# Attention value products in two column halves, with a product for the row maxima between them

**Trace summary.** How to read it: one execution, slowest core, us unless ns; L and a number is a source line. 1 busy time by engine, 2 the same in 40 slices (tenths; PEclk the granted TensorE clock), 3 DMA queues, 4 the chain that set the end, 5 groups by cost and what they waited for, 6 DMA issues and landing times. The chain is left out here.

```text
span 1441.9 us, 24894 instructions
## 1 busy us (share of the span) xinstructions
PE 1216.9 (84%) x7952; PEld 633.7 (44%) x7952; DVE 1003.2 (70%) x2744; ACT 713.7 (49%) x1111; POOL 297.0 (21%) x430
## 2 busy tenths in 40 slices
PE   6648488846899999999999999999999999678476
PEld 5546233423434344444444444444444432447365
DVE  5747154536877888888888888888888870127465
ACT  2212355510165666666666666666666668322121
POOL 5748255540000000000000000000000000245667
PEclk9999788875588999999999999999999999995589
DMA  9266177785170071080080080080070000470264
GB/s 327 54 185 168 46 231 234 221 176 144 18 107 6 5 98 37 2 125 10 2 129 6 2 129 6 3 128 6 12 118 6 5 9 5 130 217 14 72 187 111
DMA packets 114301, 125.67 MB, mean 87 GB/s; under 512 B 50714, under 2 KB 85471, under 8 KB 109896
## 3 DMA queue, kind: packets, MB, share of 16 engines
q1 hardware_dynamic: 105320, 122.39, 37.2%
q0 software_dynamic: 8864, 1.81, 0.6%
HBM read 83.68 MB, written 69.25 MB: 106 GB/s over the span
## 5 line engine op out<-in xcount | busy, mean ns | idle before, releaser
L942 ACT ACTIVATE prob<-psum 128x1024 f32<-128x1024 f32 (+3 forms) x640 | 541.5, 896 | 278.8 <-PE psum L1124 157.8
L1413 DVE TENSOR_REDUCE pmax<-psum 128x1 f32<-128x512 f32 x768 | 488.9, 685 | 52.5 <-PE psum L1102 49.9
L1102 PE MATMUL psum<-ks,qs 48*128 48x512 f32 (+3 forms) x1280 | 462.3, 476 | 48.6 <-DMA ks<-k_d 25.6
L1102 PEld LDWEIGHTS psum<-ks,qs 48*128 48x128 f32 x1280 | 203.2, 194 | 364.2 <-DVE pmax L1413 197.8
L1124 PE MATMUL psum<-qs,ks 50*128 50x512 f32 (+3 forms) x1280 | 317.3, 403 | 12.4 <-ACT prob L942 9.7
L1145 PE MATMUL psum<-prob,vg 128*32 128x512 f32 (+3 forms) x2560 | 309.4, 557 | 0.0
L1415 DVE CUSTOM_DVE_ANT_0 unread_max<-psum,mask_q 128x128 bf16<-128x128 f32 (+3 forms) x512 | 230.7, 486 | 51.2 <-PE psum L1102 49.6
L829 POOL TENSOR_TENSOR mhl<-nmax,mhl 128x16 f32<-128x16 f32 x32 | 7.0, 218 | 869.2 <-DVE mhl L1425 869.2
L1124 PEld LDWEIGHTS psum<-qs,ks 50*128 50x128 f32 x1280 | 164.9, 190 | 41.5 <-ACT prob L942 34.8
L1131 PE MATMUL psum<-mask_k,ident_b 64*128 64x128 bf16 (+1 forms) x1024 | 95.1, 211 | 0.0
L893 ACT CAST xnT<-psum 128x256 fp32r<-128x256 f32 x78 | 29.1, 373 | 131.5 <-PE psum L1030 125.1
(11 more groups left out here) (133 smaller groups left out, 1080.5 us busy)
## 6 DMA issues: line engine op xcount, KB each, us to landing
xs<-xr_d SPq DMA_DIRECT2D x78, 256.5 KB
qs<-q_d SPq DMA_DIRECT2D x48, 256.0 KB, 9.0
ks<-k_d SPq DMA_DIRECT2D x48, 256.0 KB, 18.7
xt<-x_d SPq DMA_DIRECT2D x64, 128.0 KB, 3.5
v_d<-vt SPq DMA_DIRECT2D x32, 256.0 KB, 3.1
q_d<-part SPq DMA_DIRECT2D x32, 256.0 KB, 2.7
k_d<-part SPq DMA_DIRECT2D x32, 256.0 KB, 3.0
vg<-v_d SPq DMA_DIRECT2D x8, 1024.0 KB, 21.4
```

What stands on the lines that cost most here:

```text
L942: act.activation(prob[:, n % NPB, 2 * p:2 * p + 2, c0:BLK], psum[:, 2 * p:2 * p + 2, c0:BLK], ACT.Exp, scale=SCALE).then_inc(c_exp, 1)
L1102: pe.matmul(psum[:, shared_bank(slot), 0:width], qs[z][p0:p0 + ROWS, h // 2, q0:q0 + P], ks[z][p0:p0 + ROWS, h // 2, c * BLK:c * BLK + wid ...
L1413: dve.reduce_max(top, psum[:, shared_bank(slot), 0:width], AX_X).then_inc(c_mxread, 1)
```

**Starting point.**

- median of 3 runs: 1448.07 us (1444.69 to 1451.15)
- the profiled execution's own time: 1443.98 us
- its span in the profile: 1441.9 us
- TensorE matmuls busy: 1216.9 us (84%)
- VectorE busy: 1003.2 us (70%)
- ScalarE busy: 713.7 us (49%)
- L1145, value products: 2560 matmul records, 309.4 us, mean 557 ns
- L1102, products for the maxima: 1280 records, 462.3 us, mean 476 ns
- L1413, VectorE's reductions: 768 records, 488.9 us, mean 685 ns

**Task.**

```python
scores = jnp.einsum('bhqd,bhkd->bhqk', q, k) * scale
scores = jnp.where(causal[None, None], -jnp.inf, scores)
attn = jax.nn.softmax(scores, axis=-1)
out = jnp.einsum('bhqk,bhkd->bhqd', attn, v)
```

**Change tried.** The value products of a full-width quad that isn't the first of its block (j > 0 and 512 columns: 24 of a group's 40) become two events, columns 0 to 256 and 256 to 512. The quad's maxima are dealt out in about four quarters: ahead of the first scores, between the two scores, ahead of the first half, and between the halves. In the last step, in which few maxima are left, two or three fall to a quad, and none comes between the halves.

```diff
@@ plan_step
-        k1 = (len(due) + 1) // 2
-        k2 = k1 + (len(due) - k1 + 1) // 2
+        back = n - LAG
+        parts = ((0, BLK),)
+        if (n >= LAG or carried) and width_of(back) == BLK and QUADS[back % NQ][1] > 0:
+            parts = ((0, BLK // 2), (BLK // 2, BLK))
+        k1 = (len(due) + 1) // 2 if len(parts) == 1 else (len(due) + 2) // 4
+        k2 = k1 + ((len(due) - k1 + 1) // 2 if len(parts) == 1 else (len(due) - k1 + 1) // 3)
+        k3 = len(due) if len(parts) == 1 else k2 + (len(due) - k2 + 1) // 2
         order += due[:k1]
         if with_scores:
-            order += [("scores", n, 0), ("exp", n, 0)] + due[k1:k2] + [("scores", n, 1)] + due[k2:]
+            order += [("scores", n, 0), ("exp", n, 0)] + due[k1:k2] + [("scores", n, 1)] + due[k2:k3]
+        else:
+            order += due[k1:k3]
         order += turns
...
-            order.append(("pv", n - LAG))
+            for c, (c0, c1) in enumerate(parts):
+                if c == 1:
+                    order += due[k3:]
+                order.append(("pv", back, max(c0, first_column(*QUADS[back % NQ])), c1))
@@ sync_step
-                    elif e[0] == "pv" and e[1] == -1 and kind == "both":
+                    elif e[0] == "pv" and e[1] == -1 and kind == "both" and e[3] == BLK:
@@ tensor_step
-                        n = e[1]
+                        _, n, c0, c1 = e
                         i, j = QUADS[n % NQ]
-                        c0 = first_column(i, j)
...
                         for h in range(HG):
-                            last = pe.matmul(psum[h * VW:(h + 1) * VW, 6, c0:BLK],
-                                             at[:, j, h * VW:(h + 1) * VW], prob[:, n % NPB, h, c0:BLK],
+                            last = pe.matmul(psum[h * VW:(h + 1) * VW, 6, c0:c1],
+                                             at[:, j, h * VW:(h + 1) * VW], prob[:, n % NPB, h, c0:c1],
                                              start=(j == 0), stop=(j == TPB * i + TPB - 1), skip_group_check=True)
-                        last.then_inc(c_pv, 1)
+                        if c1 == BLK:
+                            last.then_inc(c_pv, 1)
```

**Outcome.** Run time went up by 4.0%.

The changed kernel took 1523.7 us, the median of 4 runs (1496.81 to 1543.97), beside 1448.8 us (1444.69 to 1451.15) for the kernel before: slower, by 5.2% of the medians and by a ratio of 1.0404 with a 95% interval of 1.0279 to 1.0529. The four, each with its mean granted clock, took 1496.81 us (0.873), 1516.88 (0.857), 1530.51 (0.844) and 1543.97 (0.836). The profiled execution is the fastest of them.

What follows compares the result with a forecast made beforehand. In attention TensorE (97.28 of 100 us busy) and VectorE (86.25) were taken to hold each other up. To 1448 us it added 17 for 168 quads and 4 for the last group, nearly 1469, taken as 1468; range 1438 to 1494.

Steps and rivals of the forecast that it cites:

- Together 1448 + 21: Whole kernel: old time plus 17 us for 168 quads and 4 us for the last group's 24, nearly 1469 us.
- The net per quad: Split attention quads with a maximum between halves: split priced at 0.35 us, at most 0.25 given back, net 0.10 us.
- A second start of the value products: On TensorE in each split quad: the part of a value product that doesn't shrink with width, paid again, 0.16 us.
- The give-back: In each quad, TensorE's standing while a weight load waits for VectorE to free a bank: at most 0.25 us returned.
- The last group: Its 24 split quads have no maxima to spare for the middle and pay about 0.16 us each, +4 us.
- The rival: Attention quads fall to VectorE's pace, four reductions, 2.51 us; 1415 us in all; chance 0.23 of over 0.5% faster.

**Why the prediction was wrong.**

It forecast slower, which held, at 1468 us with a range of 1438 to 1494; measured were 1523.7 us, and even the fastest run, 1496.8, lay outside.

*The main cause* of the measured outcome is TensorE's clock, for which the prediction had no term. In the changed kernel's trace the granted clock dropped to 0.50 (1.2 of 2.4 GHz) at 469 us and stayed there for 92 us, with TensorE busy 91.96 of 92 us; in the kernel before it stood at 1.00 in that place. That one stretch cost about 36 us: 28.8 us in the first group's last block (72.7 us for 43.9), 5.2 in the next block (14.4 for 9.2) and 2.0 in the one behind it (23.0 for 21.1), each beside the same block at the full clock. It is about two thirds of that run's 52.8 us. The other three runs have lower mean clocks, 0.857, 0.844 and 0.836, and longer spans, in proportion. With time at the half clock as twice (1 - mean clock) times the span, the fastest and the slowest run lie 126 us of half clock and 47.2 us of span apart, 0.37 us for each; taken back to the 285 us at half clock of the kernel before, about 18 us of the loss are left. So by this estimate 18 us or so are the split's own, and 35 to 82 us the clock's; in the fastest run 5.3 us of these lie ahead of the first split quad, and so aren't due to the change.

*The step that failed* is the sum itself, "Together 1448 + 21": a net cost per split quad, added to the old time. It prices every quad at the clock of the kernel before, 0.98 in its row from 700 to 800 us, and carries that to the changed order unasked; time lost at the half clock isn't among its terms. In its place the runs showed 35 to 82 us lost there. That a slowdown was forecast and came is in good part luck: the cost that it counted is the smaller part of it.

*The net per quad* at the full clock, forecast at 0.10 us, came out: two pairs of groups that ran at the full clock throughout give 2.0 and 2.3 us, about 0.09 us for each of 24 split quads. Its two parts aren't shown so well. A second start of the value products was priced at 0.16 us, and in the timeline two halves of 0.57 us for a whole of 0.99 make 0.15. But with the halves back to back, no maximum between, a whole group at the full clock took 104.8 us for 104.6, so there that start is hidden. The give-back was counted at no more than 0.25 us, half of a weight load's 0.52 us wait for VectorE; in one full-clock group those waits fell by 11.0 us, 0.46 us a split quad, and the waits that no other engine ends rose by 11.3. Most of these waits are covered by products still running (in the group before, TensorE's records fill 101.0 of 104 us), so these sums show that the two cancel, not what either is worth. VectorE gained nothing: its waits for a maximum were 8.5 us in the group before and 9.0 after.

*The last group*, forecast at 4 us more because its halves have nothing between them, cost nothing: it was 3.9 us shorter, 87.8 for 91.7, and had 10.2 us less at half clock, which at 0.37 makes up for it. Nor is the premise quite so: by the program's order six of that group's 24 split quads do have a maximum between.

*The rival*, that the quad falls to VectorE's pace of 2.51 us and the kernel ends at 1415 us, didn't come about: the quad shown at full clock went from 2.71 to 2.70 us.

*What brings the long stretches* was narrowed by runs. Halves alone, no maximum between: 1458.22 us beside 1456.39, clocks 0.880 to 0.898, no long stretch in the trace. Split with a maximum between in the later six groups alone: 1498.26 us and again 92 us at half clock. With 12 split quads a group in a row, in the last block, four of ten runs took 1478 to 1482 us at clocks near 0.878, and six 1443 to 1449 us; with 12 a group but a whole quad between each two, ten runs stayed within 1438.31 and 1459.0 us. So it takes a row of quads that have a maximum in the middle of their value products, and it takes chance. In the changed kernel's trace the clock fell at the start of the last block in five groups, ahead of the first split quad each time. Four times it was back after 3.4 us, before that quad began; the once that it wasn't, it stayed down through the row of 12 and for 30 us of unsplit quads behind it. Where only every second quad was split, a split quad that began with the clock down was followed by the full clock within 7 us.

The Trainium skill, page "TensorE: Matmul & The Clock Gate", section "What's actually happening", tells of half rate as the state of rest, which activity releases. Here the trace agrees with the two levels, but not with busy records as a sign of release: 91.96 us busy of 92 at the lower one. The same page of the Trainium skill, section "HAM oscillation — how this bites in real kernels", prices time at the lower level at one half of it, which would be an estimate of 46 us for 92; measured were 36.

*Left open*: what in a split quad keeps the clock down isn't shown, nor why it stays down for some unsplit quads behind. The runs tell the order of work in which it stays, not what the chip looks at. The dealing of the maxima into quarters was never run with whole value products, so its part isn't known. Why a fall at the start of a block lasts until the first split quad in some groups and runs and not in others is open too.

**What to carry to other kernels.**

Where TensorE runs close to full, look at the granted clock by stage before and after, and at the spread of several runs; a change of order whose own cost is tenths of a microsecond can cost tens through the clock. A reordering that interleaves two shapes of product more finely should be tried with plain stretches between: here 12 split quads a group cost nothing measurable when every second one was left whole. And removing an engine's wait pays only if what removes it is cheaper than the wait; here they were 11.3 and 11.0 us a group.

**What the runs showed of the hardware.**

TensorE can be busy nearly without a gap at half clock for 92 us (91.96 and 91.74 us of 92), in two traces of different kernels, at different places (469 and 684 us), and be back at 1.00 in the next group with no rest between, as at 561 us. In the three long stretches the clock was already down when a row of split quads began, and came back only behind it. One kernel can so have two separate times from the same instructions: 1458.2 and 1489.6 us, twice each, with the first two groups split, or 1443 to 1449 and 1478 to 1482 us with the last block of each group split.
